# Block 0 routed after block 5, normalisation chains moved, weight loads between constants

## The diff under test

Block 0 moves from fifth to sixth place in the order, and its start from slot 46 to 55; block 5 starts at 51 as before. GpSimd runs the chain for the first six blocks in order, VectorE for the last two (before: the last one). For the first six, everything from the normalisation on stands one slot later. Four weight loads are issued between GpSimd's constants instead of behind them.

```diff
-    ORDER = list(range(1, NB // 2 + 1)) + [0] + list(range(NB // 2 + 1, NB))
-    START = [19, 27, 35, 43, 46, 51, 59, 66]
-
+    ORDER = list(range(1, NB - 2)) + [0] + list(range(NB - 2, NB))
+    START = [19, 27, 35, 43, 51, 55, 59, 66]
+
+    POOLED = 6
     AT_ADD, AT_NORM, AT_TURN, AT_COPY, AT_GATE = 1, 3, 4, 4, 6
     AT_CHOOSE, AT_SECOND, AT_EXP, AT_PLACE, AT_PROB, AT_ASSIGN = 6, 7, 7, 8, 8, 8
+    LATER = [1] * POOLED + [0] * (NB - POOLED)
...
                     pool.memset(bits[:, b, k:k + 1], k << (2 * (STEPS - 1 - b)))
+            for i in range(4, 6):
+                load_weights(i)
             pool.memset(pad[:, :, :], 0.0)
...
             link(pool.tensor_scalar(is_p0[:, :], is_p1[:, :], -1.0, 1.0, ALU.mult, ALU.add))
 
+            for i in range(6, 8):
+                load_weights(i)
             pool.wait_ge(s_small, 80)
...
             unit_column()
-            for i in range(4, 2 * NPC):
+            for i in range(8, 2 * NPC):
                 load_weights(i)
             bias_row()
             for i, b in enumerate(ORDER):
-                if i < NB - 1:
+                if i < POOLED:
                     scale(i, b, routed)
                 if i:
                     scatter(i - 1, routed)
...
                     if n == START[i] + AT_ADD:
-                        add_features(i, b, routed, scale=(i == NB - 1))
-                    if n == START[i] + AT_NORM:
+                        add_features(i, b, routed, scale=(i >= POOLED))
+                    if n == START[i] + LATER[i] + AT_NORM:
                         normalise(i, b, routed)
                         cut_rows(i, routed)
-                    if n == START[i] + AT_CHOOSE:
+                    if n == START[i] + LATER[i] + AT_CHOOSE:
                         choose(i, b, routed)
```

More of the change, by code:

```diff
@@ L878, in _ @@
                     if n == START[i] + AT_ADD:
-                        add_features(i, b, routed, scale=(i == NB - 1))
-                    if n == START[i] + AT_NORM:
+                        add_features(i, b, routed, scale=(i >= POOLED))
+                    if n == START[i] + LATER[i] + AT_NORM:
                         normalise(i, b, routed)
                         cut_rows(i, routed)
-                    if n == START[i] + AT_CHOOSE:
+                    if n == START[i] + LATER[i] + AT_CHOOSE:
                         choose(i, b, routed)
-                    if n == START[i] + AT_SECOND:
+                    if n == START[i] + LATER[i] + AT_SECOND:
                         choose_second(i, b, routed)
-                    if n == START[i] + AT_PROB:
+                    if n == START[i] + LATER[i] + AT_PROB:
                         probabilities(i, b, routed)
-                    if n == START[i] + AT_ASSIGN:
+                    if n == START[i] + LATER[i] + AT_ASSIGN:
                         assign(i, routed)
@@ L1098, in _ @@
                 for i in range(NB):
-                    if n == START[i] + AT_COPY:
+                    if n == START[i] + LATER[i] + AT_COPY:
                         copy_norm(i, routed)
-                    if n == START[i] + AT_EXP:
+                    if n == START[i] + LATER[i] + AT_EXP:
                         exp_diff(i, routed)
@@ L1299, in _ @@
                         features_back(i, b, routed)
-                    if n == START[i] + AT_TURN:
+                    if n == START[i] + LATER[i] + AT_TURN:
                         normal_transpose(i, routed)
-                    if n == START[i] + AT_GATE:
+                    if n == START[i] + LATER[i] + AT_GATE:
                         gate(i, routed)
-                    if n == START[i] + AT_PLACE:
+                    if n == START[i] + LATER[i] + AT_PLACE:
                         places(i, routed)
```

## What the kernel has to compute

```python
def layer(x, adj):                       # x: 4096 x 128, adj: 4096 x 4096
    sim = tanh(adj * adj) * (adj > 0)
    new_adj = keep_top_k(sim, 350)       # per row
    feat = relu(new_adj @ (tanh(_layernorm(x) @ W_proj + b_proj) @ W_gcn) + b_gcn)
    x = x + feat
    h = _layernorm(x)
    scores = h @ Wg.T + bg               # 8 experts
    top2 = top_k(scores, 2); p = softmax(top2)
    for e in range(8):                   # each row meets only its two experts
        y = relu(h @ W1[e].T + b1[e]) @ W2[e].T + b2[e]
        out += combine[..., e:e+1] * y
    return x + out
```

## The kernel as it stood

| | before |
|---|---|
| median of three runs | 542.13 us |
| profiled execution, its own time | 544.7 us |
| span of its profile | 542.9 us |
| TensorE busy | 419.1 us (77%) |
| VectorE busy | 358.1 us (66%) |
| ScalarE busy | 339.6 us (63%) |
| GpSimd busy | 253.4 us (47%) |
| ScalarE square of a chunk, 64 times | 1897 ns each |
| ScalarE tanh of a chunk, 64 times | 1910 ns each |
| VectorE mark of a chunk, 56 of the 64 | 2291 ns each |
| GpSimd scatter DMA issue, 64 times | 1351 ns each |

### Its profile

One profiled execution on the slowest core, in us unless ns is written; L12 is line 12 of the kernel. 1 busy time (PEld: TensorE's weight loads), 2 busy tenths in 40 slices (PEclk: granted clock), 3 DMA queues, 4 the chain that ended last, 5 costly groups with the idle time before them and its releaser, 6 DMA issues.

```text
span 542.9 us, 9010 instructions
## 1 busy us (share of the span) xinstructions
PE 419.1 (77%) x2671; PEld 260.8 (48%) x2672; DVE 358.1 (66%) x835; ACT 339.6 (63%) x345; POOL 253.4 (47%) x421
## 2 busy tenths in 40 slices
PE   0799988997986999998394898220999898989800
PEld 0455433343433455444141443110799797979700
DVE  5986299977997995777393795741455454555335
ACT  1799968799967977999386794000456454545400
POOL 2079511006007718547558837752266646464600
PEclk9999999999899899999698898655799999999965
DMA  8568299865656774884475560113333323232078
GB/s 243 233 249 293 96 340 335 298 258 228 199 190 229 221 266 185 279 312 173 156 247 180 205 231 10 55 37 110 80 85 90 85 55 87 58 91 60 25 202 261
DMA packets 44695, 95.55 MB, mean 176 GB/s; under 512 B 5684, under 2 KB 32744, under 8 KB 36464
## 3 DMA queue, kind: packets, MB, share of 16 engines
q1 hardware_dynamic: 33472, 80.06, 43.6%
q0 software_dynamic: 6048, 12.72, 7.1%
q10 hardware_dynamic: 5136, 2.30, 1.5%
HBM read 83.28 MB, written 12.67 MB: 177 GB/s over the span
## 4 chain that ended last, share of the span: by engine, by line
PE 23%; issue 8%; DVE 7%; POOL 5%; SPq 4%; DMA 3%; ACT 0%; POOLq 0%; DVEq 0%
PE bank L1371 3%; PE bank L1373 3%; PE bank L1372 3%; PE bank L1392 3%; PE bank L1393 3%; PE bank L1394 3%; PE bank L1261 2%; SPq L455 2%; POOL routed_rows L564 2%; DVE marks L812 2%; POOL expert_rows L594 2%; PE bank L1359 2%; DMA tbuf<-expert_rows 1%; DVE nrm L736 1%; PE bank L1381 1%
## 5 line engine op out<-in xcount | busy, mean ns | idle before, releaser
L1261 PE MATMUL bank<-tbuf,g_sb 128*128 128x512 f32 x512 | 238.5, 615 | 4.5 <-ACT tbuf L1012 2.9
L1261 PEld LDWEIGHTS bank<-tbuf,g_sb 128*128 128x128 f32 x512 | 96.6, 197 | 117.6 <-issue 106.0
L812 DVE SCALAR_TENSOR_TENSOR marks<-abuf,marks 128x2048 bf16<-128x2048 int32 x56 | 128.3, 2291 | 1.1
L1008 ACT ACTIVATE tbuf<-abuf 128x2048 f32<-128x2048 f32 x64 | 121.4, 1897 | 9.6 <-DMA abuf<-in_adj_tiles 4.6
L1012 ACT ACTIVATE tbuf<-tbuf 128x2048 f32<-128x2048 f32 x64 | 122.3, 1910 | 2.0
L594 POOL DMA_INDIRECT expert_rows<-abuf x78 | 76.7, 983 | 70.1 <-ACT abuf L1128 41.2
L564 POOL DMA_INDIRECT routed_rows<-aug,slots x64 | 86.5, 1351 | 35.2 <-issue 19.9
L1122 ACT ACTIVATE tbuf<-bank 128x512 f16<-128x512 f32 x78 | 46.5, 597 | 47.3 <-PE bank L1373 46.0
L974 DVE SCALAR_TENSOR_TENSOR tbuf<-bank,tbuf 128x512 f16<-128x512 f32 x78 | 51.9, 689 | 35.7 <-ACT tbuf L1122 35.7
L1392 PE MATMUL bank<-w2h,tbuf 128*128 x312 | 56.4, 224 | 0.0
L1393 PE MATMUL bank<-w2l,tbuf 128*128 x312 | 56.3, 223 | 0.0
(11 more groups left out here) (222 smaller groups left out, 563.8 us busy)
## 6 DMA issues: line engine op xcount, KB each, us to landing
abuf<-in_adj_tiles SPq DMA_DIRECT2D x64, 1024.0 KB, 5.2
abuf<-routed_rows SPq DMA_DIRECT2D x41, 130.0 KB
wstage<-in_w POOLq DMA_DIRECT2D x16, 256.0 KB, 5.1
tbuf<-expert_rows SPq DMA_DIRECT2D x16, 256.0 KB, 5.8
out<-xres ACTq DMA_DIRECT2D x8, 256.0 KB, 5.4
expert_rows<-abuf POOLq DMA_INDIRECT x78
routed_rows<-pad SPq DMA_DIRECT2D x9, 130.0 KB, 3.2
routed_rows<-aug,slots POOLq DMA_INDIRECT x64, 3.9
```

The costliest lines, as they stand in the source:

```text
L812: dve.scalar_tensor_tensor(mark, bits_in, 1.0, mark, ALU.min, ALU.add).then_inc(s_raw, 1)
L1008: act.activation(tbuf[:, n % NBUF, :, :], abuf[:, n % NBUF, :, :], ACT.Square).then_inc(s_sq, 1)
L1261: last = pe.matmul(ps_feat[ib % 2][:, :], g_sb[:, c, :], tbuf[:, buf, cc, :], start=(c == 0), stop=(c == C - 1))
```

## Expected

ScalarE was taken as the chunk stage's busiest engine, losing time while VectorE waited for GpSimd's chain. Gains of 25 us (13, 2, 6 and 4) less 5 for the tail took 20 off 542: 522 us, between 509 and 537.

## Timing with the edit

Faster: a run takes 3.2% less time than it did.

The changed kernel takes 524.88 us (median of 10 runs, 522.57 to 525.74), beside 541.93 us for the kernel before (10 runs, 538.86 to 545.61). The ratio is 0.9676, 95% interval 0.9645 to 0.9707: 17 us, or 3.2%, faster.

A forecast was written before the change was run, and what follows sets the result against it.

The forecast's parts named there:

- the spacing of block 0: Chunk stage, 260 to 340 us: spreading the starts around block 0 returns 13 us of 18 lost, then 2 more.
- the slot more: Chunk stage, 140 to 220 us: a further slot for GpSimd's chain, about 4 us long, returns 6 of roughly 17 us.
- the loads: Earlier weight loads remove most of VectorE's 15.0 us wait; four buffers hide much of it, so 4 us counted.
- the tail: End of the chunk stage: scatters bunched there were charged 5 us against the gain.
- VectorE's own chain for block 6: Late in the chunk stage: VectorE running block 6's chain itself saves about 6 us.
- The wait of block 6's cut for block 5's scatter: Slot 62: the cut waits for a 16 us scatter assigned at slot 60; VectorE loses some 8 us.
- The rival, the last scatters holding the experts: Four last scatters, 16 us each, queue behind slot 60, hold the first expert load; near 544 us; no separate chance.

## Looking back

### Why the prediction was right

The prediction gave 522 us, 509 to 537, and faster; 524.88 us were measured. Its mechanism holds: ScalarE lost time because VectorE waited, for GpSimd's normalisation chains and for weights, and the change takes such waits away. It added 15 us for the spacing of block 0, 6 for the slot more and 4 for the loads, and took off 5 for the tail. By stage these sizes come out roughly. At the kernel's end spacing and slot less the tail gave 10.7 us, VectorE's chain included, where 16 was forecast, and the loads 5.6 where 4 was; that the two misses have opposite signs and partly cancel is luck.

**The main cause.** VectorE stands still less: its waits for GpSimd's normalisation chains fell from 38.5 to 19.7 us (with one of 8.8 us that the profile lists as "issue") and its waits for weights from 15.7 to 1.4, and ScalarE finished its last chunk at 306.2 us instead of 330.7. Three contributions make up 16.3 of the 17 us, the rest being that the kernel before measured 541.93 us beside the changed kernel and 541.17 beside some of the others. The early weight loads are the largest single part: alone on the kernel before they gave 5.6 us, and with them taken out of the changed kernel it took 531.43 us, 6.5 more. The later slot added 3.3 us to them (535.60 us with loads alone, 532.29 with loads and slot); taken out of the changed kernel it cost 2.1, and alone it was not run. The new order and VectorE's chain for block 6 brought the other 7.4 (532.29 to 524.88), and they work as a pair: alone on the kernel before the order gave 2.7 us and the chain 3.0; on top of loads and slot the order without the chain gave 0.9, the chain without the order 3.1, both 7.4; on top of the loads alone both gave 8.6 (535.60 to 526.98). How much they lend each other, some 4 us, is known to about half its size.

**The spacing of block 0, put at 15 us of 25.** This was the term that was most wrong in size. From block 5's features to block 6's normalisation the lead did grow from 8.9 to 20.7 us, 11.8 where 15 was forecast. But with the new order alone the kernel took 539.56 us, 2.7 less than the kernel before. There block 6's features came 17.5 us earlier, but block 0's routing now lay between them and block 6's normalisation, and block 6's chain on GpSimd stood behind the scatter of block 5; VectorE waited 9.5 us for it. The prediction booked VectorE's own chain for block 6 as a saving of about 6 us in the tail, and not as a condition of the spacing. In the changed kernel it is what lets the spacing count: with GpSimd running block 6's chain again, VectorE waited 11.5 us and the kernel took 531.41.

**The weight loads, put at 4 us.** Alone they brought 5.6. VectorE's wait of 15.0 us for the fifth weight piece is gone. Of what was not won, some 7 us came back as VectorE's own operations, which take that much longer there in the changed kernel, as told below; how much the four chunk buffers had hidden, as the prediction had it, was not measured. Whether the loads give more with GpSimd's constants moved elsewhere was not tried.

**The slot more, put at 6 us.** The lead between blocks 2 and 4 grew by 6.0 us, from 3.0 to 9.0, as forecast. With the slot taken back the kernel lost only 2.1 us: it lost 5.5 between blocks 2 and 4, but its trace was 1.2 us ahead at block 2, and 2.6 us less were lost between the normalisations of blocks 6 and 7.

**The wait of block 6's cut for block 5's scatter, put at 8 us.** It was 2.2 us. The scatter took 14 us where 16 was feared (first issue 301.78, landed 315.64), but VectorE needed 12 us, not two slots of 4, to get to the cut (301.5 to 313.5): statistics and chain for block 6, two marks of 2.3 us and block 0's first choice come between.

**The tail, put at 5 us with the scatters bunched at the end.** It was 4.6 us, but in good part for another reason, so the match is partly luck. The normalisations of blocks 6 and 7 lie 22.1 us apart, before 17.5: the 2.2 us of the wait just named lie between them, and so do block 0's last steps on VectorE (320.1 to 323.1 us), behind which TensorE starts block 6's gate at 323.26. With block 6's chain back on GpSimd that wait for the scatter doesn't occur, and the distance was 19.6.

**The rival, the last scatters holding the experts, put at 544 us.** It did not happen. The last scatter's issue ended at 354.1 us, the zero rows that pad the experts' lists landed at 361.3, and these, not the scatter, released the first load at 362.0. The last three scatters also took 10 us each and not 16; VectorE's last mark had ended by 319.0, and its pass over the marks by 320.2. The 16 us had been read from a scatter in the middle of the marks.

### What to carry to other kernels

On an engine that serves two streams in order, spreading one stream's starts can move the queueing to whichever block now stands behind the other stream's long item, as it did here to block 6; look for that block before counting the gain, and see whether the engine that would wait for that block's work can do it itself. A gain at an early milestone isn't a gain at the end: here a lead of 28.4 us at block 6's features was one of 16.1 at the experts' first load, in part because the new order had put work off past the early one, so take the difference at the stage's last milestone too. A load that stands behind set-up work on an in-order engine can be worth as much as a rescheduling of the main loop: here 5.6 us came from moving four DMA issues, as much as order and chain gave when each was changed alone (2.7 and 3.0).

### What the runs showed of the hardware

With the loads early, VectorE no longer sat idle from 49 to 64 us, and its work ran beside GpSimd's constants. Both then got slower. Timeline of VectorE in the changed kernel:

```profile
56.88 4.21 DVE L818 SCALAR_TENSOR_TENSOR marks<-abuf,marks 128x2048 bf16<-128x2048 int32 x1
61.13 1.49 DVE L821 TENSOR_TENSOR marks<-marks 128x1024 bf16<-128x1024 bf16 x1
...
64.86 3.16 DVE L815 TENSOR_SCALAR marks<-abuf 128x2048 bf16<-128x2048 int32 x1
```

Elsewhere the first of these takes 2.29 us, the second 0.69 and the third 1.22; added up over the operations from 54 to 69 us, VectorE lost about 7 us. GpSimd's timeline, the same constants, first of the kernel before,

```profile
49.31 1.03 POOL L535 TENSOR_SCALAR b_f<-b_f 2x1024 f32<-2x1024 f32 x1
...
53.76 1.11 POOL L538 TENSOR_SCALAR b_f<-b_f,is_p 2x1024 f32<-2x1024 f32 x1
```

and then of the changed one:

```profile
52.27 2.97 POOL L541 TENSOR_SCALAR b_f<-b_f 2x1024 f32<-2x1024 f32 x1
...
59.05 3.03 POOL L544 TENSOR_SCALAR b_f<-b_f,is_p 2x1024 f32<-2x1024 f32 x1
```

An operation of 1.0 us takes 3.0. The times fit a wait for the other engine: GpSimd's of 52.27 ends at 55.24, 0.9 us after the VectorE mark that ran from 52.06 to 54.34, and the mark of 56.88 ends at 61.09, 2.15 us after a GpSimd operation that ran from 56.49 to 58.94. The Trainium skill, page "SBUF — State Buffer", section "Who interferes with whom", says that a VectorE instruction with two inputs in SBUF contends with a GpSimd instruction that reads SBUF, through a shared port pair that is locked for one of them. The trace agrees: the mark of 2.29 us, which has two such inputs, took 4.21. But this isn't all that the trace shows: the operation at 64.86 has one such input and took 3.16 us where it takes 1.22, and a GpSimd memset beside it, which only writes, took 1.24 us (66.88 to 68.12) where it took 0.17 before. The sentence on two inputs doesn't cover these two.

The same shows in GpSimd's chain. Its 22 small operations take 5.9 us when VectorE is all but idle (289.41 to 295.27 in the changed kernel), and about 10 us when marks run beside them (323.17 to 333.08 before), single operations of 0.2 us taking 2.2. So VectorE's own marks made part of the wait that VectorE then had for the chain; on VectorE the chain of block 6 took 3.1 us.
